# Routing weights stored once and read back by repeating transfers, in place of a selector product, for the last two chunks of a second MoE stage

**Profile.** The page is one execution under the profiler, slowest core; times in us unless marked ns, Lnnn a source line. Parts: engine busy times, 40 slices in busy tenths (PEclk is TensorE's granted clock), DMA queues, the critical chain, the costliest instruction groups (busy, mean ns, idle before and its releaser), DMA issues.

```text
span 469.0 us, 8511 instructions
## 1 busy us (share of the span) xinstructions
PE 434.9 (93%) x3064; PEld 235.9 (50%) x3064; DVE 365.7 (78%) x770; ACT 314.4 (67%) x628; POOL 175.2 (37%) x189
## 2 busy tenths in 40 slices
PE   1989999999995799999999999998999999999996
PEld 0656666666651323232323232323437777767673
DVE  2958777778867899999999999998445686876753
ACT  5364667665563788888888888888786445464543
POOL 5174555544462503030303030304222454454553
PEclk9999999999995999999999999999998999999998
DMA  8720000311652140202020200000000000000000
GB/s 245 166 63 12 0 3 0 123 58 46 203 201 93 49 131 3 92 2 92 2 92 2 92 2 3 3 2 2 0 2 0 2 0 1 1 25 22 1 22 23
DMA packets 21598, 22.07 MB, mean 47 GB/s; under 512 B 2962, under 2 KB 17170, under 8 KB 21556
## 3 DMA queue, kind: packets, MB, share of 16 engines
q1 hardware_dynamic: 21556, 21.53, 15.3%
HBM read 11.74 MB, written 9.44 MB: 45 GB/s over the span
## 4 chain that ended last, share of the span: by engine, by line
PE 73%; DVE 10%; ACT 7%; issue 4%; POOL 4%; DMA 1%; POOLq 0%; DVEq 0%; ACTq 0%
PE ps L1001 15%; PE ps L987 10%; PE ps L774 7%; PE ps L954 7%; PE ps L776 6%; PE ps L775 6%; ACT pr L752 4%; PE ps L841 3%; PE ps L822 3%; PE ps L835 3%; PE ps L836 3%; PE ps L964 2%; PE ps L893 2%; POOL hl L476 2%; DVE pr L1209 1%
## 5 line engine op out<-in xcount | busy, mean ns | idle before, releaser
L752 ACT ACTIVATE pr<-ps 128x512 f32<-128x512 f32 (+2 forms) x320 | 153.5, 567 | 28.0 <-PE ps L987 26.4
L476 POOL TENSOR_TENSOR hl<-pr,hh 128x512 fp32r<-128x512 f32 x79 | 102.1, 1294 | 96.6 <-ACT hh L576 96.5
L1296 DVE TENSOR_REDUCE m<-ps 128x2 f32<-128x1024 f32 (+1 forms) x96 | 108.2, 1172 | 3.5 <-PE ps L954 1.9
L1199 DVE TENSOR_TENSOR pr<-ps,pr 128x512 f32<-128x512 f32 x80 | 55.1, 689 | 55.8 <-ACT pr L546 43.6
L515 POOL TENSOR_SCALAR_AFFINE_SELECT pr<-pr 128x512 f32<-128x512 f32 x64 | 41.6, 661 | 143.2 <-ACT pr L752 143.1
L546 ACT ACTIVATE pr<-ps 128x512 f32<-128x512 f32 x80 | 47.6, 596 | 67.5 <-PE ps L776 66.7
L987 PE MATMUL ps<-Qs,Ks 50*128 50x512 bf16 (+3 forms) x384 | 82.9, 329 | 4.0 <-ACT pr L752 2.8
L1001 PE MATMUL ps<-pr,Vs 128*9 128x512 f32 (+3 forms) x768 | 79.9, 488 | 0.9 <-POOL pr L515 0.9
L954 PE MATMUL ps<-Ks,Qs 48*128 48x512 bf16 (+3 forms) x384 | 71.9, 333 | 6.7 <-DVE m L1296 5.2
L987 PEld LDWEIGHTS ps<-Qs,Ks 50*128 50x128 bf16 x384 | 25.1, 93 | 79.1 <-ACT pr L752 70.8
L1209 DVE TENSOR_TENSOR pr<-ps,pr 128x512 f32<-128x512 f32 x80 | 54.3, 681 | 1.4 <-PE ps L822 0.7
(11 more groups left out here) (134 smaller groups left out, 631.2 us busy)
## 6 DMA issues: line engine op xcount, KB each, us to landing
rows<-oT SPq DMA_DIRECT2D x48, 128.0 KB
Qs<-rows SPq DMA_DIRECT2D x16, 256.0 KB, 3.5
Ks<-rows SPq DMA_DIRECT2D x16, 256.0 KB, 4.1
rows<-pads SPq DMA_DIRECT2D x2, 1024.0 KB, 11.3
x<-in_x SPq DMA_DIRECT2D x1, 768.0 KB, 10.1
out_dram<-x SPq DMA_DIRECT2D x3, 256.0 KB, 2.3
oT<-in_w_gate SPq DMA_DIRECT2D x1, 640.0 KB, 4.7
oT<-in_w_up SPq DMA_DIRECT2D x1, 640.0 KB, 6.1
```

Of the source, the lines that this page charges most:

```text
L476: pool.tensor_tensor(hl[:, g % 2, :], hidden(ffn_sems.index(s), g), hh[:, g % 2, :].bitcast(F32), ALU.subtract)\
L752: act.activation(pr[:, U % NPB, h:h + n, 0:w], ps[:, st_bank(i), 0:n * w].rearrange("k (h q) -> k h q", h=n), ACT.Exp)\
L1199: dve.tensor_tensor(su[:, g % 3, :], ps[:, U_BANKS[f % 2], :], sg[:, f % 2, :], ALU.mult).then_inc(s["su_done"], 1)
L1296: dve.reduce_max(old[:, pair:HQ:PAIRS], ps[:, banks[0]:banks[1] + 1, 0:w], AX.X).then_inc(a_done, 1)
```

**Timings so far.**

| what | value |
|---|---|
| median of three runs | 471.9 us (470.18 to 471.98) |
| profiled execution, its own time | 470.71 us |
| its span in the profile | 469.0 us |
| TensorE products busy | 434.9 us, 93% of the span |
| VectorE busy | 365.7 us, 78% |
| ScalarE busy | 314.4 us, 67% |
| GpSimd busy | 175.2 us, 37% |
| TensorE's share of the chain that ended last | 73% |
| from 360 to 448 us: TensorE busy | 87.61 of 88 us |

**Reference program.**

```python
x = x + 0.5 * ffn(layernorm(x))
x = x + attn(layernorm(x))
x = x + 0.5 * ffn(layernorm(x))

def ffn(xt):                      # 16 experts of 64 hidden units, top 2; one shared expert of 256
    gates = softmax(xt @ Wg.T)
    scores, inds = top_k(gates, 2)
    scores = scores / sum(scores)
    g = einsum('td,ehd->teh', xt, We_gate)
    u = einsum('td,ehd->teh', xt, We_up)
    h = silu(g) * u
    y_all = einsum('teh,edh->ted', h, We_down)
    y = sum(take(y_all, inds) * scores)
    shared = silu(xt @ Ws_gate.T) * (xt @ Ws_up.T) @ Ws_down.T
    return y + sigmoid(xt @ Wsg.T) * shared
```

**Patch.** In chunks 2 and 3 of the second stage the selector products are gone. The routing weights of the chunk are turned into rows in float32 (`turn_c`), copied to SBUF and stored to DRAM once (17 x 512 values), and read back by nine transfers that repeat each expert's row over 64 partitions (the shared expert's over 128). The order of the hidden units in the weights is changed so that a block holds experts f and f + 8. VectorE multiplies silu into the up projection inside its PSUM bank, and then that bank by the tile read back. The up projection uses three banks and the gate projection two in these chunks. The front of chunks 2 and 3 is moved to earlier blocks, and with it the last steps of attention that it needs: those of chunk 2 end in block (0, 7), those of chunk 3 run from (0, 8) to (1, 5), and the weights of chunk 1 are turned at the end of (0, 9). Pairs are (chunk, block). Lines in the diff that are only "..." are left out.

```diff
+SPREAD_BANKS = (1, 2, 3)
...
+OUT_TURNS = {(0, 0): (2, 0), (0, 2): (2, 2), (0, 8): (3, 0), (1, 0): (3, 2)}
+OUT_NORMS = {(0, 1): (2, 0), (0, 3): (2, 2), (0, 9): (3, 0), (1, 1): (3, 2)}
+OUT_BACK = {(0, 4): 2, (1, 2): 3}
+OUT_COPY = {(0, 5): 2, (1, 3): 3}
+OUT_PROJECT = {(0, 6): 2, (1, 4): 3}
+OUT_ADD = {(0, 7): 2, (1, 5): 3}
...
+SPREAD = (2, 3)
+SPREAD_USES = (1,)
+PIECES = ((0, 1), (1, 2), (2, 4), (4, 8))
...
+def spread(use, c):
+    return use in SPREAD_USES and c in SPREAD
...
+def u_bank(use, g):
+    if spread(use, g // NF):
+        return SPREAD_BANKS[(g - SPREAD[0] * NF) % len(SPREAD_BANKS)]
+    return U_BANKS[g % NF % 2]
+def g_bank(use, g):
+    first = SPREAD[0] * NF + (2 if use == 0 else 0)
+    extra_free = use in SPREAD_USES and g >= first and (use == 1 or g // NF == SPREAD[0])
+    return EXTRA_BANK if extra_free and g % 2 == 0 else G_BANK
...
+def stats_block(use, c):
+    return 9 if not spread(use, c + 2) else 6 if use == 0 and c == 0 else 7
...
+        def c_tiles(use, c, lo, hi):
+            if lo == NF - 2:
+                return hid[:, 2 + c - SPREAD[0], :].unsqueeze(1)
+            if use == 1:
+                return stacks4[c - SPREAD[0]][:, lo:hi, :]
+            if c == SPREAD[0]:
+                return hid[:, 8 + lo:8 + hi, :]
+            return stacks2[lo // 4][:, lo % 4:(hi - 1) % 4 + 1, :]
...
+            def spread_weights(use, c):
+                sp.wait_ge(ffn_sems[use]["cT_ready"], c + 1)
+                sp.dma_start(cd[use, c, :, :], lgT[:]).then_inc(c_stored[use], 16)
+                sp.wait_ge(c_stored[use], (c - SPREAD[0] + 1) * 16)
+                for i, (lo, hi) in enumerate(PIECES):
+                    for half in range(2):
+                        sp.dma_start(c_tiles(use, c, lo, hi)[half * MH:(half + 1) * MH, :, :].rearrange("p f t -> p (f t)"),
+                                     cd[use, c, half * (NF - 2) + lo:half * (NF - 2) + hi, :].rearrange("f t -> (f t)")
+                                     .unsqueeze(0).broadcast_to([MH, (hi - lo) * CH])).then_inc(c_spread[use][c - SPREAD[0]][i], 16)
+                sp.wait_ge(ffn_sems[use]["h_ready"], SPREAD[0] * NF)
+                sp.dma_start(c_tiles(use, c, NF - 2, NF - 1).rearrange("p f t -> p (f t)"),
+                             cd[use, c, E:E + 1, :].broadcast_to([P, CH])).then_inc(c_spread[use][c - SPREAD[0]][len(PIECES)], 16)
...
+            spread_weights(1, 2)
             for c in range(NCH - 1):
+                if c == NCH - 2:
+                    spread_weights(1, 3)
...
+                def evac_c(self, c):
+                    act.wait_ge(self.s["cT_psum"], c + 1)
+                    act.activation(lgT[:], ps[0:NR, FRONT_BANK, :], ACT.Copy).then_inc(self.s["cT_ready"], 1)
...
+                            early = spread(self.use, c + 1)
                             if c + 1 < NCH:
-                                if f == 3 + lag:
+                                if f == (1 if early else 3 + lag):
                                     self.evac_xT(c + 1)
-                                if f == 5 + lag:
+                                if f == (3 if early else 5 + lag):
                                     self.evac_lgT(c + 1)
+                            if early and f == 8:
+                                self.evac_c(c + 1)
+                            if weights_out and c == 1 and early and f == 0:
+                                self.evac_cT(c)
                             before(c, f)
                             if c or f:
                                 self.silu(c, f)
-                            if f == 1 + lag and (c or not weights_out):
+                            if f == 1 + lag and not spread(self.use, c) and (c == 0 or not early) and (c or not weights_out):
                                 self.evac_cT(c)
...
                             self.high_h(c * NF + f - 2)
-                            if f == 1 + lag and c + 1 < NCH:
+                            if f == 1 + lag and c + 1 < NCH and not early:
                                 self.norm(c + 1)
                             after(c, f)
-                            if f == 7 + lag and c + 1 < NCH:
+                            if f == (5 if early else 7 + lag) and c + 1 < NCH:
                                 self.tanh(c + 1)
+                            if f == 9 and spread(self.use, c + 2):
+                                self.norm(c + 2)
...
+                def turn_c(self, c):
+                    pe.wait_ge(self.s["cp_ready"], c + 1)
+                    for t in range(TC):
+                        ins = pe.transpose(ps[0:NR, FRONT_BANK, t * P:(t + 1) * P], cf[:, t, :], ident[:])
+                    ins.then_inc(self.s["cT_psum"], 1)
                 def up(self, c, f, between=lambda: None):
                     s, g = self.s, c * NF + f
-                    ge(pe, s["sg_ready"], g)
-                    self.product(ps[:, G_BANK, :], wgh[:, f, :], wgl[:, f, :], c).then_inc(s["g_psum"], 1)
+                    ge(pe, s["sg_ready"], g if g_bank(self.use, g) == g_bank(self.use, g - 1) else g - 1)
+                    self.product(ps[:, g_bank(self.use, g), :], wgh[:, f, :], wgl[:, f, :], c).then_inc(s["g_psum"], 1)
                     between()
-                    ge(pe, s["su_done"], g - 1)
-                    self.product(ps[:, U_BANKS[f % 2], :], wuh[:, f, :], wul[:, f, :], c).then_inc(s["u_psum"], 1)
+                    if spread(self.use, c) and g - SPREAD[0] * NF >= len(U_BANKS):
+                        pe.wait_ge(s["h_ready"], g - 2)
+                    else:
+                        ge(pe, s["su_done"], g - 1)
+                    self.product(ps[:, u_bank(self.use, g), :], wuh[:, f, :], wul[:, f, :], c).then_inc(s["u_psum"], 1)
                 def weights(self, g):
-                    if g < 0:
+                    if g < 0 or spread(self.use, g // NF):
                         return
                     s, (c, f) = self.s, divmod(g, NF)
                     if f == 0:
...
                             early(c, f, 0)
-                            if f == 1 + lag and (c or not weights_turned):
+                            early_front = spread(self.use, c + 1)
...
+                            elif f == 1 + lag and not spread(self.use, c) and (c == 0 or not early_front) and (c or not weights_turned):
                                 self.up(c, f, lambda: self.turn_weights(c))
                             elif c or f:
                                 self.up(c, f)
...
                                 self.weights(c * NF + f - 1)
                             self.down(c * NF + f - 3)
                             if c + 1 < NCH:
-                                if f == 2 + lag:
+                                if f == (0 if early_front else 2 + lag):
+                                    if early_front and c == 1 and weights_turned:
+                                        pe.wait_ge(self.s["cT_ready"], c + 1)
                                     self.turn_x(c + 1)
-                                if f == 4 + lag:
+                                if f == (2 if early_front else 4 + lag):
                                     self.logits(c + 1)
-                                if f == 5 + lag:
+                                if f == (3 if early_front else 5 + lag):
                                     self.turn_logits(c + 1)
+                                if early_front and f == 7:
+                                    self.turn_c(c + 1)
                             after(c, f)
+                            if weights_turned and c == 0 and f == 9 and spread(self.use, 2):
+                                self.turn_weights(1)
                     self.weights(NCH * NF - 1)
                     for g in range(NCH * NF - 3, NCH * NF):
                         self.down(g)
...
-                k = CB + c
-                if c < CB:
-                    if f == 0:
-
-                        pe.wait_ge(o_ready, 2 * NN)
-                        ge(pe, xa_added, k if c else 0)
-                        turn_o(k, 0, SIDE_BANK)
-                        turn_o(k, 1, EXTRA_BANK)
-                    if f in (2, 4):
-                        pe.wait_ge(at_done, k * TC + f - 1)
-                        turn_o(k, 1 + f // 2, SIDE_BANK)
-                    if f == 6:
-                        turn_at(k, SIDE_BANK)
-                    if f == 8:
-                        project_out(k, SIDE_BANK)
+                if (c, f) in OUT_TURNS:
+                    k, i = OUT_TURNS[c, f]
+                    if i:
+                        pe.wait_ge(at_done, k * TC + i)
+                    else:
+                        ge(pe, xa_added, k if k > CB else 0)
+                    turn_o(k, i, SIDE_BANK)
+                    turn_o(k, i + 1, EXTRA_BANK)
+                if (c, f) in OUT_BACK:
+                    turn_at(OUT_BACK[c, f], SIDE_BANK)
+                if (c, f) in OUT_PROJECT:
+                    project_out(OUT_PROJECT[c, f], SIDE_BANK)
```

(115 more changed lines are left out.)

**Outcome.** Slower: a run takes 1.2% more time than it did.

| kernel | median | ratio to the kernel before |
|---|---|---|
| before | 471.48 us | |
| changed | 477.31 us (474.61 to 477.86, 4 runs) | 1.0121, 95% interval 1.0098 to 1.0143 |

What follows compares the result with a forecast made beforehand. The prediction took TensorE to set the pace where the change acts, as long as other engines keep up. It summed 471.9 - 4.2 + 1.5 = 469.2 and said 469.0 us, range 465.5 to 474.5 us.

Steps and rivals of the forecast that it cites:

- One selector product costs 0.22 us, 19 of them 4.2 us: Second stage, chunks 2 and 3: of 20 removed TensorE products, 19 win time at about 0.22 us each, 4.2 us together.
- VectorE keeps up with a block of 2.1 us, also when it writes into a bank: Chunks 2 and 3: VectorE's two products of 0.68 us per block, now in a bank, fit a block of about 2.1 us.
- The transfers arrive with a small margin: Chunks 2 and 3: 2.25 MB per chunk come in about the order of use, small margin for the 1 MB piece.
- the way to a slower kernel that I named: Repeated reads at half rate, 1 MB piece some 4 us late in both chunks, about 476 us; slower by over 0.5%: 0.25.
- The earlier attention output and statistics of chunk 2 cost 1.5 us of waiting: Chunk 0: 2.2 us of VectorE work comes two blocks sooner, ahead of chunk 1's weights; counted as 1.5 us lost.
- the bank that VectorE's product of block 8 reads, 1.8 us: Chunk 0: 2.2 us of work ahead of that product, against a 0.4 us margin before TensorE reuses its bank: 1.8 us waiting.
- Little is added on TensorE: Chunks 2 and 3: the change puts little new work on TensorE; no size was given.
- the sum: Whole kernel: 471.9 us, less 4.2 us for selector products, plus 1.5 us of waiting in chunk 0, is 469.2 us.

**Why the prediction was wrong.**

**Main cause.** In the changed kernel the small operations by which VectorE computes routing weights fall on GpSimd's 1.3 us instructions that make the low part of the hidden units, and stand still until these end: four of them took 1.25 to 1.31 us in place of 0.17 to 0.23 us. They lie on the path to the weights that TensorE now wants sooner, so TensorE, which had hardly waited before, stood still; and in the longest gap its clock fell to half speed for 6.8 us, 5.8 us of them with work, which cost 2.9 us. With just four of these GpSimd instructions cut to an eighth of their columns the changed kernel took 470.08 us in place of 477.31, while the same cut in the kernel before changed nothing (471.35 us).

**The sum, as the runs give it.** From 477.31 us: 3.0 us are the half clock, since the kernel with useless products in the gap took 474.27 us. A further 4.2 us are the waits behind the collisions (474.27 - 470.08), among them 0.56 us for which TensorE waited for a low part itself. What is left is the change without them, 1.1 us faster than the kernel before (470.08 against 471.14 us, timed on the same chip). Some tenths of these differences are due to a stretch of half clock ahead of the second stage, which not every run has (below); by the profiles, which leave that out, the second stage took 119.6 us in the changed kernel, 2.9 us of it lost to the clock and 3.7 us to waits that go with the collisions, 113.1 without them, and 114.0 in the kernel before with the same cut.

**"One selector product costs 0.22 us, 19 of them 4.2 us": right.** A block of chunk 3 went from 2.31 to 2.10 us, and 19 times 0.21 is 4.0 us. With the collisions gone, the blocks from the first gate product of chunk 2 to the end took 25.18 + 30.11 = 55.3 us against 26.80 + 32.90 = 59.7 in the kernel before with the same cut: 4.4 us won, although 0.8 us of waiting is still in it. Not all of it is the selectors', since the weights of chunk 2 are now turned in chunk 1.

**"VectorE keeps up with a block of 2.1 us, also when it writes into a bank": right.** In chunk 3 the product into PSUM took 0.70 us, that from PSUM with a tile read back 0.68, and VectorE waited 0.81 us for TensorE in each block.

**"The transfers arrive with a small margin": right, and the way to a slower kernel that I named wasn't it.** VectorE never waited for a tile in the changed kernel. The margin was under a block: with the weights turned one block later VectorE waited 3.9 us for tiles.

**"The earlier attention output and statistics of chunk 2 cost 1.5 us of waiting": this step failed; the place was right, the size and a part of the mechanism weren't.** The gaps at the end of chunk 0 sum to 3.06 us, and the half clock adds 2.9 us. I had sized the wait by the bank that VectorE's product of block 8 reads, 1.8 us; there TensorE waited only 0.30 us, and then 0.56 us for a low part and 2.20 us for the weights. I had the 2.2 us of work that were put ahead of the weights, but took the weights operations at their length of before, where in chunk 0 only one of them had met the very end of a low part (0.34 us in place of 0.17). A full collision stood in the trace of the kernel before, in chunk 3 (1.20 us in place of 0.23), and I gave it no term. The weights operations' length isn't their own: the two of chunk 1 that met a low part took 2.1 us more than they should. It was also no matter of order only. With the weights computed first, and the attention output behind them, the waits only moved to the hidden units and summed to 3.8 us. With the moved attention steps alone, and every selector product kept, the kernel took 474.63 us. And even with the collisions gone chunk 0 is 3.5 us longer than in the kernel before with the same cut, where I had counted 1.5.

**The clock wasn't in the sum at all.** The trace of the kernel before showed such a stretch: a granted clock of 0.86 from 350 to 355 us and of 0.80 from 355 to 360, behind gaps of 0.90 and 0.83 us. I read the 1.5 us of waiting as 1.5 us of time. A gap of 2.20 us, behind two smaller ones, cost 2.9 us more by the profile, 3.0 us by the times. It need not: the kernel with the float32 weights turned a block later has the same three gaps, and its profiled run kept the whole clock.

**"Little is added on TensorE" left out the weights of chunks 2 and 3.** They too are wanted in the block after they are computed, and cost 1.01 and 1.76 us of waiting, of which 0.8 us are left when four low parts are cut to an eighth. The collisions account for the rest.

**What was no part of it.** The profiled run of the changed kernel also lost 3.1 us ahead of the second stage, with the clock at half for 6.8 us after 160 us, where only the order of the hidden units was changed. 13 of the 19 runs of the kernel before have the lower mean clock that goes with such a stretch (0.979 or 0.980, 470.9 to 472.2 us, against 0.986 and 469.9 to 470.2 us in three; the other three have 0.983), and so have three of the four runs of the changed kernel (0.974, with the later half clock in it). So both medians hold it. In the profiled run of the kernel before with the four low parts cut the clock was at half for 3.4 us in the same place. That it has nothing to do with the change was read from these clocks, and not tried by itself.

What stays open: without the collisions chunk 0 is still 3.5 us longer than in the kernel before with the same cut (29.28 against 25.74 us). Of this 0.29 and 1.06 us are waits at its end, 0.8 us are eight transposes and 0.3 us the turning of chunk 1's weights, both taken over from chunk 1. The rest, 1 us, wasn't taken apart. When the half clock follows a gap and when it doesn't is open too: the same gaps came with and without it.

**What to carry to other kernels.**

When work of VectorE is moved to make room, look at what GpSimd runs at the new time. Short operations on tiles in SBUF (here a tensor_scalar and several tensor_tensor) can each be held up until a GpSimd instruction ends, so a chain of them needs that much slack ahead of its consumer, or a place where GpSimd is idle. A gap in front of a TensorE that sets the pace has to be priced twice, as the gap and as the half clock that may follow it; a gain of 0.2 us per block is gone with one such gap.

**What the hardware showed that I had not expected.**

- An operation on 128x4 numbers in SBUF took 1.26 us beside a 1.3 us GpSimd instruction, and 0.30 us when that instruction was cut to 0.34 us. Operations of 128x512 with an operand in PSUM took 0.68 us in either case.
- Eight products whose result nobody reads, put into a gap of 2.2 us, made the kernel 3.0 us faster, since the clock stayed at 2.4 GHz. The page *TensorE: Matmul & The Clock Gate* of the Trainium skill, section "What's actually happening", says that the throttled state is the default and that activity releases it. The trace agrees with it here. But a gap doesn't always bring the half clock: in the kernel with the weights computed first gaps of 2.45, 0.38, 0.56 and 0.45 us within 8.2 us left the clock whole in the profiled run, and so did gaps of 0.31, 0.56 and 2.21 us in the kernel with the float32 weights turned a block later, where the changed kernel had the half clock behind 0.30, 0.56 and 2.20 us.
